# A graph layer and routed experts: every 13th column in a tile, features in packets of 13 rows, x ahead of the second piece

## The edit

A tile takes, of the 416 columns that a partition group holds of a piece, every 13th (columns k, k + 13, k + 26, ...) instead of 32 neighbours. The sum over all columns is the same. Each partition then needs 13 neighbouring rows of item_feat (6656 bytes) instead of 13 single rows (512 bytes each) spread by 32; the features come in six parts of 13 tiles. VectorE's transposes read `nat` with a step of 13 elements (52 bytes); their output is laid out as before. In the first chunk alone, the rows of x and the last 32 columns (`rem_nat`) are issued ahead of the second piece of adj.

```diff
-    FEAT_PARTS = [(0, 8), (8, 24), (24, 40), (40, 56), (56, 68), (68, KT)]
+    FEAT_PARTS = [(i * KP, (i + 1) * KP) for i in range(PIECES)]
@@ load_features
-                                  item_feat[g * GI + a * BLK:g * GI + b * BLK, :].rearrange("(k j) f -> j k f", j=BLK)
+                                  item_feat[g * GI + a * BLK:g * GI + b * BLK, :].rearrange("(j k) f -> j k f", j=BLK)
@@ sync
+            def bring_x(k):
+                after(sp, x1_ready, k.c - 1)
+                xr = k.rows(x)
+                move_rows(sp, k, ...)
+                after(sp, rem_turned, k.c)
+                sp.dma_start(rem_nat[:, 0:k.n // BLK, :], ...).then_inc(rem_loaded, 16)
...
                 for i in range(PIECES):
+                    if starting and i == 0:
+                        bring_x(k)
                     if k.there and not (starting and i == 0):
                         load_adj(sp, k, i, range(NG) if starting and i == 1 else (0, 1))
-                    if i == 1 and k.there:
-                        after(sp, x1_ready, k.c - 1)
-                        ...
+                    if i == 1 and k.there and not starting:
+                        bring_x(k)
@@ tensor
-                        if a <= item_groups[q][0] < a + 4:
+                        if a in item_groups[q]:
                             pe.wait_ge(feat_loaded[n], 16 * (NG + (n == len(FEAT_PARTS) - 1)))
@@ vector, first piece
                     ins = dve.transpose(adjT[:, 0, j, :], nat[:, 0:2, :, :].rearrange("p s r j -> p (s r) j")
-                                        [:, :, j * BLK:(j + 1) * BLK])
+                                        .rearrange("p r (j k) -> p r k j", k=KP)[:, :, j, :])
@@ vector, the other pieces
                             dve.transpose(adjT[:, i % TS, :, a * BLK:b * BLK].rearrange("p k (r a) -> p r k a", a=BLK),
-                                          nat[:, s, 0:b - a, :].rearrange("p r (k j) -> p r k j", j=BLK)
+                                          nat[:, s, 0:b - a, :].rearrange("p r (j k) -> p r k j", k=KP)
                                           ).then_inc(adj_turned, 1)
```

More of the change, by code:

```diff
@@ L471, in _ @@
             load_features(sp, range(NG), range(1, len(FEAT_PARTS)))
+            def bring_x(k):
+                after(sp, x1_ready, k.c - 1)
+                xr = k.rows(x)
+                move_rows(sp, k, lambda t, t0, m: xin[0:m, k.s, t, :], lambda t, t0, m: xr[t0:t0 + m, :],
+                          (xin[:, k.s, :, :], xr.rearrange("(t p) d -> p t d", p=P) if not k.last else None),
+                          x_loaded[k.s], 16)
+                after(sp, rem_turned, k.c)
+                sp.dma_start(rem_nat[:, 0:k.n // BLK, :],
+                             k.rows(adj)[:, REM0:N].rearrange("(r a) j -> a r j", a=BLK)
+                             ).then_inc(rem_loaded, 16)
             def step(k):
```

## The computation

```python
# x 10000x128, adj 10000x10000, item_feat 10000x128, all fp32; 8 experts, H = 512
h = item_feat @ W_item.T + b_item
x = x + relu(adj @ h + layernorm(x) @ W_user.T + b_user)
# then, for each row: layernorm, router, the best 2 of 8 experts (128 -> 512 gelu -> 128), weighted
x = x + moe(layernorm(x))
```

## Where the time went without the edit

| | before |
|---|---|
| median of 3 runs | 1796.89 us |
| the profiled execution, its own time | 1791.84 us |
| its span | 1790.1 us |
| TensorE matmul busy | 1668.9 us (93%) |
| VectorE busy | 1525.4 us (85%) |
| DMA, mean over the span | 268 GB/s |
| DMA packets | 346,818, of 479.90 MB |
| VectorE's 238 transposes of adj | 834.3 us |

### One profiled run, no edit

One profiled execution on the slowest core, in us unless ns is written; L12 is line 12 of the kernel. 1 busy time (PEld: TensorE's weight loads), 2 busy tenths in 40 slices (PEclk: granted clock), 3 DMA queues, 4 the chain that ended last, 5 costly groups with the idle time before them and its releaser, 6 DMA issues.

```text
span 1790.1 us, 23828 instructions
## 1 busy us (share of the span) xinstructions
PE 1668.9 (93%) x6278; PEld 1059.1 (59%) x6278; DVE 1525.4 (85%) x2512; ACT 598.5 (33%) x549; POOL 1233.3 (69%) x1115
## 2 busy tenths in 40 slices
PE   5899999999999999999999999999997599999960
PEld 5555555555555555555555555555565478888850
DVE  2778898998998998998998998998988678888855
ACT  2322222222222222222222222222222288888850
POOL 0476568678678678678778768768777447787870
PEclk9999999999999999999999999999998599999995
DMA  9999999999999999999999999999976732222218
GB/s 211 298 316 325 324 314 318 325 316 326 327 304 335 318 322 329 330 310 330 328 317 325 328 317 324 332 315 316 337 224 198 181 89 83 81 83 80 83 58 349
DMA packets 346818, 479.90 MB, mean 268 GB/s; under 512 B 34233, under 2 KB 337937, under 8 KB 346001
## 3 DMA queue, kind: packets, MB, share of 16 engines
q1 hardware_dynamic: 204816, 250.33, 47.6%
q10 hardware_dynamic: 130880, 206.22, 35.1%
q0 software_dynamic: 11072, 22.76, 3.8%
HBM read 443.84 MB, written 35.37 MB: 268 GB/s over the span
## 4 chain that ended last, share of the span: by engine, by line
PE 63%; DVE 15%; issue 7%; POOL 7%; DMA 4%; SPq 3%; DVEq 0%; ACT 0%; POOLq 0%; ACTq 0%
PE bank L824 31%; DVE adjT L994 8%; PE bank L928 6%; PE bank L916 6%; PE bank L837 5%; PE bank L832 5%; PE bank L834 5%; POOL y_slots L776 2%; DVE xn L982 2%; POOL adj_rest L705 2%; PE bank L419 2%; SPq L410 2%; DMA y_far<-y_slots 2%; POOL expert_regions L714 2%; PE bank L425 1%
## 5 line engine op out<-in xcount | busy, mean ns | idle before, releaser
L994 DVE STREAM_TRANSPOSE adjT<-nat 128x3328 f32<-128x3328 f32 x238 | 834.3, 3544 | 87.4 <-PE bank L837 87.4
L705 POOL TENSOR_TENSOR adj_rest<-adjT,adj_high 128x512 fp32r<-128x512 f32 (+1 forms) x600 | 733.2, 1254 | 212.1 <-ACT adj_high L599 212.1
L824 PE MATMUL bank<-adjT,h_rows 128*128 128x512 f32 (+1 forms) x1920 | 832.2, 586 | 3.5 <-DVE h_rows L965 3.0
L824 PEld LDWEIGHTS bank<-adjT,h_rows 128*128 128x128 f32 x1920 | 359.5, 190 | 417.2 <-issue 402.6
L599 ACT ACTIVATE adj_high<-adjT 128x2560 fp32r<-128x2560 f32 (+1 forms) x120 | 274.9, 2291 | 799.9 <-PE bank L837 799.7
L776 POOL DMA_INDIRECT y_slots<-spare,place_now x188 | 236.0, 1255 | 100.8 <-issue 60.7
L832 PE MATMUL bank<-adj_high,h_high 128*128 128x512 f32 (+1 forms) x600 | 278.3, 464 | 0.0
L837 PE MATMUL bank<-adj_rest,h_high 128*128 128x512 f32 (+1 forms) x600 | 235.1, 392 | 4.8 <-POOL adj_rest L705 3.4
L834 PE MATMUL bank<-adj_high,h_rest 128*128 128x512 f32 (+1 forms) x600 | 231.4, 386 | 0.0
L714 POOL DMA_INDIRECT expert_regions<-rows,dest x158 | 159.0, 1006 | 41.3 <-issue 40.7
L832 PEld LDWEIGHTS bank<-adj_high,h_high 128*128 128x128 f32 x600 | 112.9, 188 | 46.6 <-issue 27.7
(11 more groups left out here) (151 smaller groups left out, 1470.2 us busy)
## 6 DMA issues: line engine op xcount, KB each, us to landing
nat<-in_adj ACTq DMA_DIRECT2D x468, 416.0 KB, 7.8
nat<-in_adj SPq DMA_DIRECT2D x468, 416.0 KB, 7.6
spare<-expert_regions SPq DMA_DIRECT2D x47, 260.0 KB, 2.9
y_near<-y_slots SPq DMA_DIRECT2D x3, 1792.0 KB, 10.4
xin<-in_x SPq DMA_DIRECT2D x19, 256.0 KB, 9.0
x_kept<-x SPq DMA_DIRECT2D x19, 256.0 KB, 10.0
h_rows<-in_L_gnn_item_feat SPq DMA_DIRECT2D x12, 256.0 KB, 8.7
y_slots<-spare,place_now POOLq DMA_INDIRECT x188
```

What stands on the lines that cost most here:

```text
L705: pool.tensor_tensor(adj_rest[:, i % TS, WHOLE + j, 0:k.n], adjT[:, i % TS, WHOLE + j, 0:k.n], adj_high[:, j, 0:k.n].bitcast(F32), ALU.sub ...
L824: pe.matmul(acc[k.s][:, 0:k.n], h_rows[:, i * KP + j, :], adjT[:, i % TS, j, 0:k.n], start=(i == 0 and j == 0), stop=False)
L994: dve.transpose(adjT[:, i % TS, :, a * BLK:b * BLK].rearrange("p k (r a) -> p r k a", a=BLK), nat[:, s, 0:b - a, :].rearrange("p r (k j) - ...
```

## Measured

Slower: a run takes 21.6% more time than it did.

The changed kernel takes 2184.29 us, median of four runs (2182.55 to 2185.0), beside 1796.83 us: a ratio of 1.2163, 95% interval 1.2138 to 1.2188. The forecast was 1786 us.

The account below looks back on a forecast made before the run. TensorE bounds the middle, so the gain comes from the start: the second piece's matmuls begin near 64 us, 10 to 11 us earlier, all reaching the end: 1796.9 - 11 = 1786 us, range 1778 to 1792.

Parts of the forecast that it names:

- That a transpose at a step of 52 bytes still takes 3.62 us: VectorE's big transposes: 3328 columns read at a step of 52 bytes still take 3.62 us; the forecast depends on it.
- The way to the other side, that a strided element takes twice the time of a neighbouring one: Rival in VectorE's transposes: 214 us needed where 135 pass, 1.58 times the pace, about 2540 us; chance of slower 0.29.
- The Trainium skill, "SBUF — State Buffer", section "Door 1: The DMA port swizzle": VectorE's strided reads: cited for a penalty on each access to a new 16-byte line, pointing to slower; no size given.
- That TensorE bounds the middle, and VectorE's slack is about 8%: From 140 to 1300 us: TensorE busy 1158.30 of 1160 us, VectorE 1069.02, leaving about 8% for slower transposes.
- That x ends the wait ahead of the second piece, and goes first at a gain: At the start: x lands at 61.74 us, behind the second piece, and VectorE's work follows; with x ahead, that piece comes last.
- That packets of 13 rows bring the second piece another 4 to 5 us: At the start: packets bring 5.1 MB of features at most 7 us sooner, likely 4 to 5; second piece lands near 57.

## Looking back

### Why the prediction was wrong

The kernel is 21.6% slower because VectorE's transposes now read fp32 elements 52 bytes apart: one transpose of 3328 columns takes 6.05 instead of 3.62 us, all 238 together 561.5 us more, and VectorE had 87 us of idle time ahead of them to give. With these reads alone put into the old kernel it took 2187.07 us (one run); with the whole change but neighbouring reads it took 1790.87.

- **That a transpose at a step of 52 bytes still takes 3.62 us: wrong, and this decides the outcome.** The prediction held it likelier than not because 1.09 ns an element asks little of the memory. The rows had no strided read and could not support that. The measured price is 1.82 ns an element of a partition (6048 / 3328). In the old kernel with its transposes reading at a step of 8 bytes one took 3.63 us, so a step as such is free; at 16 bytes it took 6.18 us and at 32 bytes 6.33 us.
- **The way to the other side, that a strided element takes twice the time of a neighbouring one: right in its mechanism, too large in its size.** It came to 2540 us, with a chance of 0.29 for slower. Measured is 6.05 / 3.62 = 1.67 times, and 2184.29 us. The method of the sum holds: from 600 to 735 us before, with 1.67 in place of 2, the transposes' 89.6 us of 135 become 149.6, with VectorE's other 35.7 us there (125.29 busy less 89.6) 185 of 135, or 1.37 times as long; measured is 25 / 19 = 1.32 by the transposes that fit in that window. The rest is VectorE's other work, which became 73 us shorter, 3.7 us for each of the 20 chunks: the two chunks of that window bring 185 to 178 us, and 178 / 135 is 1.32.
- **The Trainium skill, "SBUF — State Buffer", section "Door 1: The DMA port swizzle"**, states 16-byte cachelines, full bandwidth from two hits on a line on, and a penalty for each access that crosses to a new one; the runs agree with that (3.63 us where two elements share 16 bytes, 6.18 where none do). The same place has 4 fp32 as the stride that is free; here 2 elements are free and 4 are not, and the measurement decides.
- **That TensorE bounds the middle, and VectorE's slack is about 8%: right.** In the kernel before VectorE idled 87.4 us ahead of its transposes, all of it until TensorE had used a piece, and all but 0.9 us of that went into hiding a part of the loss.
- **That x ends the wait ahead of the second piece, and goes first at a gain: right.** With only x put ahead in the old kernel, the second piece's matmuls begin at 68.63 instead of 74.74 us, and the kernel takes 0.9970 of its time (0.9957 to 0.9983).
- **That packets of 13 rows bring the second piece another 4 to 5 us: wrong.** With packets and early x but neighbouring reads the second piece's matmuls begin at 72.31 us, 3.7 later than with x alone, and the kernel gained 3.5 us by the medians instead of the 11 forecast. The features did come sooner: in the changed kernel SyncE's last issue of them went out at 16.9 instead of 38.2 us, and TensorE no longer waits for them once the first are there. But the prediction left the first piece of adj where it was, and that comes on ScalarE's queue, q10, at the same time as the features on SyncE's, q1. The next lines show both queues from 25 to 35 us, in the kernel before and in the changed kernel (packets, MB, share of the 16 engines). Before, q1 moved 1529 packets beside 958 of q10; after, the two moved nearly as many packets, 508 and 513, and the first piece got 0.80 instead of 1.52 MB. Of all packets after, 249 are between 2 and 8 KB (1021 less 772); only the features have such, 6656 bytes each, so they are 1.66 of q1's 1.71 MB. The second piece's packets on q1 begin only at 40.4 us. With neighbouring reads VectorE then waits 12.59 us for the first piece, until 42.40, and reaches the second at 59.72 us. By then that piece is there: no packet moves between 57 and 59.3 us, and VectorE does not wait for it, while with x alone it waits for its last half until 61.33. So the second piece came sooner, but its matmuls waited for a VectorE that was late from the first. Packets without the early x were not run; since x alone left the first piece in its place, that this is the packets' doing rests on the traces.

The two queues before:

```profile
q10 hardware_dynamic: 958, 1.52, 71.3%
q1 hardware_dynamic: 1529, 0.76, 42.1%
```

The two queues after, below the line of all packets:

```profile
DMA packets 1022, 2.53 MB, mean 253 GB/s; under 512 B 179, under 2 KB 772, under 8 KB 1021
...
q1 hardware_dynamic: 508, 1.71, 69.0%
q10 hardware_dynamic: 513, 0.80, 34.4%
```

### What to carry to other kernels

A rearrangement that makes a DMA's packets longer by giving a compute engine a strided read moves a cost of the start, paid once, into an operation that runs in every step: ask first how much slack that engine has there (87 us here) and what one operation costs at the new step. When no row shows such a step, the honest sum has two branches, and the branch that multiplies the commonest instruction deserves the larger share of doubt, or a run of that instruction alone. And larger packets on one queue can slow the other queue's transfer (here 0.80 instead of 1.52 MB in 10 us) and make it the one that holds up the start: look at which transfer the next stage waits for after the change.

### What the runs showed of the hardware

VectorE's 32x32 block transpose of fp32 runs at 1.09 ns an element of a partition with steps of 4 and 8 bytes in its reads and at 1.82 to 1.90 ns with 16, 32 and 52 bytes (3328 columns in 3.62, 3.63, 6.18, 6.33 and 6.05 us).

VectorE's normalising of x (`xn`, 128x128) took a median of 1299 ns before and 335 ns after, although nothing of it was changed. The two lines, before and after:

```profile
L982 DVE TENSOR_SCALAR xn<-xin,ln_mean_var,ln_rstd x79: 303/1299/1580, 70.1 to 1332.0; 128x128 f32<-128x128 f32 x78, 32x128 f32<-32x128 f32 x1
```

```profile
L987 DVE TENSOR_SCALAR xn<-xin,ln_mean_var,ln_rstd x79: 292/335/483, 75.7 to 1724.8; 128x128 f32<-128x128 f32 x78, 32x128 f32<-32x128 f32 x1
```

The traces show what goes with it. Before, 65 of all 158 normalisings (of x and of the new x) ran beside no `adj_rest` of GpSimd, and took 304 to 349 ns; the 93 that ran beside one took a median of 1322 ns. After, 156 of the 158 run beside none. No run moved `adj_rest` alone, so that it is the cause is not shown by an experiment. With neighbouring reads in the changed kernel the mean is 830 ns again, beside 883 before. The two groups of normalisings take 42.5 instead of 113.0 us, which is most of the 73 us that VectorE got back.
